# Four one-hot buffers in the count stage, and a group's sums added half by VectorE and half by DMA

**Profiler page.** How to read it: one execution, slowest core, us unless ns; L and a number is a source line. 1 busy time by engine, 2 the same in 40 slices (tenths; PEclk the granted TensorE clock), 3 DMA queues, 4 the chain that set the end, 5 groups by cost and what they waited for, 6 DMA issues and landing times.

```text
span 1288.8 us, 22124 instructions
## 1 busy us (share of the span) xinstructions
PE 1131.4 (88%) x4466; PEld 717.6 (56%) x4535; DVE 870.6 (68%) x2266; ACT 754.3 (59%) x1730; POOL 587.5 (46%) x605
## 2 busy tenths in 40 slices
PE   1889788778789999999977999999999999999955
PEld 0556444444448778778864555555555555555444
DVE  9999966665545422233468888888888888888615
ACT  4455455555551211130047888888889888888634
POOL 2677878871000000000016766666676667766400
PEclk9999899999999999999988999999999999999978
DMA  7221111110001110011054777777777777777722
GB/s 248 59 65 14 13 11 12 11 11 3 0 1 34 42 34 1 1 42 34 16 209 120 176 183 181 178 175 184 172 179 179 182 181 177 181 176 181 152 40 80
DMA packets 49786, 126.88 MB, mean 98 GB/s; under 512 B 10125, under 2 KB 16597, under 8 KB 49485
## 3 DMA queue, kind: packets, MB, share of 16 engines
q0 software_dynamic: 33408, 99.40, 33.9%
q1 hardware_dynamic: 16330, 26.85, 6.2%
HBM read 66.88 MB, written 10.92 MB: 60 GB/s over the span
## 4 chain that ended last, share of the span: by engine, by line
PE 45%; DMA 14%; DVE 13%; issue 13%; POOL 9%; POOLq 2%; ACT 1%; DVEq 1%; ACTq 0%
DMA agg<-sums_sb 14%; PE ps L1287 11%; PE ps L1178 8%; PE ps L1246 8%; PE ps L1251 6%; DVE spread L904 5%; POOL rows L460 4%; POOL hid L503 2%; PE ps L1362 2%; POOL gather_idx L455 2%; PE ps L1197 2%; DVE oh_dst L965 1%; PE ps L1376 1%; PE ps L1375 1%; PE ps L1169 1%
## 5 line engine op out<-in xcount | busy, mean ns | idle before, releaser
L460 POOL DMA_INDIRECT rows<-node_rows,gather_idx x184 | 188.9, 1026 | 81.1 <-issue 41.7
L1362 PE MATMUL ps<-WF,hid 128*128 128x512 f32 x552 | 193.4, 459 | 2.0 <-POOL hid L503 2.0
L1376 PE MATMUL ps<-msg,hot 128*128 128x512 f32 x368 | 187.9, 592 | 0.0
L1375 PE MATMUL ps<-msg,hot 128*128 128x512 f32 x368 | 187.7, 591 | 0.0
L627 ACT ACTIVATE AT_r<-ps 128x512 f32 (+1 forms) x276 | 125.3, 526 | 98.7 <-PE ps L1251 98.7
L725 ACT ACTIVATE msg<-msg,rec 128x128 f32<-128x128 f32 x552 | 178.8, 388 | 1.9 <-DVE msg L1089 1.8
L507 POOL MEMSET agg<- 128x5120 f32 x1 | 4.4, 4365 | 355.2 <-PE ps L1178 355.2
L1246 PE MATMUL ps<-oh_dst,oh_own 128*128 128x512 bf16 (+1 forms) x508 | 115.3, 347 | 47.5 <-DVE oh_dst L965 35.6
L1287 PE MATMUL ps<-GN,AT_r 128*128 128x512 f32 x600 | 143.2, 393 | 3.3 <-DVE GN L887 3.3
L473 POOL DMA_DIRECT2D agg<-sums_sb x92 | 90.1, 979 | 105.9 <-DMA agg<-sums_sb 89.2
L1362 PEld LDWEIGHTS ps<-WF,hid 128*128 128x128 f32 x552 | 105.6, 191 | 43.0 <-issue 30.2
(11 more groups left out here) (215 smaller groups left out, 2028.2 us busy)
## 6 DMA issues: line engine op xcount, KB each, us to landing
agg<-sums_sb POOLq DMA_DIRECT2D x92, 512.0 KB, 4.7
x_in<-in_x SPq DMA_DIRECT2D x18, 256.0 KB, 3.7
raw<-in_L_gnn_Ws_neigh SPq DMA_DIRECT2D x3, 1024.0 KB, 7.1
edge_slots<-pads SPq DMA_DIRECT2D x8, 368.0 KB, 10.0
rec<-edge_slots SPq DMA_DIRECT2D x1, 2944.0 KB, 9.7
rows<-node_rows,gather_idx POOLq DMA_INDIRECT x184, 4.2
node_rows<-TAB SPq DMA_DIRECT2D x10, 256.0 KB, 2.7
out<-X SPq DMA_DIRECT2D x9, 256.0 KB
```

The lines of the kernel that those rows point to most:

```text
L460: pool.indirect_dma_start(out=rows[:, h, k, :], out_offset=None, in_=table[:, :], in_offset=bass.IndirectOffsetOnAxis(ap=gather_idx[:, h, ...
L1362: last = mm(ps[:, 2 + k % 2, :], hid[:, h, h_part, k * P:(k + 1) * P], WF[:, w_part, :, :], start=False, stop=(j == 2))
L1375: mm(ps[:, bank, :], own, msg[:, k, M_SA:M_SA + 4, :], start=first, stop=last_k)
L1376: mm(ps[:, bank + 1, :], own, msg[:, k, M_SA + 4:M_ALL, :], start=first, stop=last_k).then_inc(s["edges_summed"], 1)
```

**Timings so far.**

| what | value |
|---|---|
| time, median of 3 | 1289.55 us (1288.36 to 1290.04) |
| profiled execution, time | 1290.93 us |
| profiled execution, span | 1288.8 us |
| granted TensorE clock, mean | 0.975 |
| busy: PE, VectorE, ScalarE, GpSimd | 1131.4, 870.6, 754.3, 587.5 us |
| count stage, 160 to 380 us: PE, VectorE, ScalarE busy | 177.3, 131.7, 124.6 us |
| edge stage, 690 to 1215 us: PE, VectorE, ScalarE, GpSimd busy | 509.3, 434.7, 453.3, 355.7 us |
| edge stage: GpSimd idle before L473, behind the DMA add before | 75.9 us |
| whole span: ScalarE's L732 (`sums_sb`), count, mean | 92, 1026 ns |
| edge stage: share of the DMA engines, rate | 0.75, 177 GB/s |

**Task.**

```python
# block 0: three layers of mean aggregation
for l in range(3):
    neigh = segment_sum(h[src], dst, num_segments=n) * inv_deg
    h = h @ Ws_self[l] + neigh @ Ws_neigh[l] + bs[l]
    if l != 2:
        h = relu(h)
x = layernorm(x + h)
# block 1: messages on edges (idx_i = src, idx_j = dst), 8 x 128 values of each edge are used
sj, vj = xs[idx_j], xv[idx_j]
W = (shifted_softplus(f_ij @ Wf1 + bf1) @ Wf2 + bf2) * rcut_ij[:, None]
m_s = s2 * W[:, :2 * F]
m_v = (v2.reshape(e, 2 * F, 3) * W[:, 2 * F:4 * F, None]).reshape(e, 6 * F)
agg = segment_sum(x_ij, idx_i, num_segments=n)
...
x = layernorm(x + block1(x))
```

**Change tried.** Count stage: four buffers of one-hots instead of two, in a loop that is unrolled by four; VectorE waits for a group's count matmuls (`group_counted`), not for the adds behind them. PSUM still has two buffers. Edge stage: of each 1024 sums a partition, ScalarE copies the first 512 to SBUF and a DMA adds them to the aggregate; VectorE adds the other 512 from PSUM to the aggregate. Both are placed a group later than the first copy was, and PE waits for both before it overwrites the banks.

```diff
--- before.py
+++ after.py
@@ -51,6 +51,18 @@
         body(2 * i + 3, 1)
     body(groups - 2, 0)
     body(groups - 1, 1)
+
+
+def over_fours(engine, groups, body):
+
+    assert groups % 4 == 0 and groups >= 12
+    for h in range(4):
+        body(h, h)
+    with engine.Fori(0, groups // 4 - 2, 1) as i:
+        for h in range(4):
+            body(4 * i + (4 + h), h)
+    for h in range(4):
+        body(groups - 4 + h, h)
 
 
 def gnn_resnorm(nc, x, src, dst, edge_f, edge_r, edge_w, ws_self, ws_neigh, bs,
@@ -204,8 +216,9 @@
         DEAD_BLOCKS = (head_end - R_AT) // (4 * NP)
 
 
-        oh_dst = at(R_WS, "oh_dst", [P, 2, GT, NP], BF16)
-        oh_own = at(R_WS + 4 * GT * NP, "oh_own", [P, 2, GT, P], BF16)
+        oh_dst = at(R_WS, "oh_dst", [P, 4, GT, NP], BF16)
+        oh_own = at(R_WS + 8 * GT * NP, "oh_own", [P, 4, GT, P], BF16)
+        assert 8 * GT * (NP + P) <= 16 * K * D
 
         COUNT_SLICES = [(a, min(a + 512, NP)) for a in range(0, NP, 512)]
         NS = len(COUNT_SLICES)
@@ -254,7 +267,7 @@
         dots = x_in[:, :, 0:3 * P].rearrange("p u (i f) -> p u i f", i=3)
         assert o <= R_G
 
-        sums_sb = at(R_G + 4 * T * REC, "sums_sb", [P, 2, NA])
+        sums_sb = at(R_G + 4 * T * REC, "sums_sb", [P, 2, NA // 2])
         assert 4 * T * REC + 8 * NA <= 8 * NB * D
 
 
@@ -275,12 +288,12 @@
             "rec_padded", "edge_copied", "norm_sq",
             "norm_ready", "dir_ready", "row_known", "key_ready", "spread_made", "lo_distance", "lo_batch", "placed", "slots_known", "at_zeroed",
             "rec_loaded",
-            "one_hots", "group_summed", "counts_stored", "deg_summed", "inv_ready",
+            "one_hots", "group_counted", "group_summed", "counts_stored", "deg_summed", "inv_ready",
             "many_ready", "h_turned", "ht_hi", "ht_done", "g_ready", "g_hi",
             "g_done", "own_ready", "own_copied", "dense_ready", "mean_ready", "dense_step", "h_ready", "z_ready", "x_turned", "xt_copied", "var_ready", "std_ready", "x1_ready", "table_ready", "table_copied",
-            "table_written", "prep", "staged_f", "f_turned", "ft_copied", "hid_ready", "turns", "pe_turns",
+            "table_written", "prep", "staged_f", "f_turned", "ft_copied", "hid_ready", "turns", "pe_turns", "dve_turns",
             "hid_abs", "hid_exp", "hid_ln", "hid_done", "w_ready", "msg_ready", "dot_step", "dot_begun", "act_turns", "hid_full", "hid_hi", "rec_hi",
-            "va_ready", "edges_summed", "agg_added", "sums_taken", "agg_zeroed", "filter_prep", "idx_copied",
+            "va_ready", "edges_summed", "agg_added", "sums_taken", "rest_added", "agg_zeroed", "filter_prep", "idx_copied",
             "agg_turned", "agg_copied", "s_ready", "s_step", "v_copied", "sv_ready", "o_ready",
             "z_step", "out_ready", "written")}
 
@@ -466,11 +479,11 @@
 
             def add_sums(g, u):
                 n = 2 * g + u
-                b = block_of(nc.gpsimd, two, n, u == 1)
+                b = block_of(nc.gpsimd, two, n, u == 0)
                 pool.wait_ge(s["sums_taken"], n + 1)
                 atleast(pool, s["agg_added"], 16 * n)
                 pool.sem_inc(s["turns"], 1)
-                pool.dma_start(agg[:, bass.ds(b * NA, NA)], sums_sb[:, u, :], accum_op=ALU.add).then_inc(s["agg_added"], 16)
+                pool.dma_start(agg[:, bass.ds(b * NA, NA // 2)], sums_sb[:, u, :], accum_op=ALU.add).then_inc(s["agg_added"], 16)
 
             def edge_group(g, h):
 
@@ -479,17 +492,19 @@
                 if left >= 1:
                     copy_index(g + 1, 1 - h)
                 for k in range(KT):
-                    if k == 2 and not (isinstance(g, int) and g == 0):
-                        add_sums(g - 1, 1)
                     if left >= 1:
                         gather(1 - h, k)
-                    if k == 1 and left >= 2:
-
-                        pool.wait_ge(s["rec_hi"], 2 * (g + 2) + 1)
-                        split_features(g + 2)
-                    if k == 1 and left >= 1:
-                        split_hidden(g + 1, 1 - h)
-                add_sums(g, 0)
+                    if k == 1:
+                        if not (isinstance(g, int) and g == 0):
+                            add_sums(g - 1, 0)
+                        if left >= 2:
+
+                            pool.wait_ge(s["rec_hi"], 2 * (g + 2) + 1)
+                            split_features(g + 2)
+                        if left >= 1:
+                            split_hidden(g + 1, 1 - h)
+                if not (isinstance(g, int) and g == 0):
+                    add_sums(g - 1, 1)
 
             def split_features(g):
                 pool.tensor_tensor(rec_f[:, :, 2:4, 0:NF],
@@ -517,6 +532,7 @@
             split_hidden(0, 0)
             pool.wait_ge(s["agg_zeroed"], 2)
             over_groups(pool, SG, edge_group)
+            add_sums(SG - 1, 0)
             add_sums(SG - 1, 1)
 
 
@@ -620,11 +636,12 @@
             loaded = {}
 
             def store_counts(g, h, counts):
-                b = block_of(nc.scalar, loaded, g, h == 0)
+                b = block_of(nc.scalar, loaded, g, h % 2 == 0)
+                u = h % 2
                 for i, (a, z) in enumerate(COUNT_SLICES):
                     act.wait_ge(s["group_summed"], NS * g + i + 1)
                     act.sem_inc(s["act_turns"], 1)
-                    act.activation(counts[:, bass.ds(b * NP + a, z - a)], psf[:, 1536 * h + a:1536 * h + z], ACT.Copy
+                    act.activation(counts[:, bass.ds(b * NP + a, z - a)], psf[:, 1536 * u + a:1536 * u + z], ACT.Copy
                                    ).then_inc(s["counts_stored"], 1)
 
             too_many = nc.scalar.value_load(many[0:1, 0:1], min_val=0, max_val=1)
@@ -632,9 +649,9 @@
                 act.wait_ge(s["at_zeroed"], NB)
                 for j in range(NB):
                     act.activation(AT[:, j * NP:(j + 1) * NP], iota_n[:, :], ACT.Copy, scale=0.0).then_inc(s["at_zeroed"], 1)
-                over_groups(act, G, lambda g, h: store_counts(g, h, AT))
+                over_fours(act, G, lambda g, h: store_counts(g, h, AT))
             with act.Else():
-                over_groups(act, G, lambda g, h: store_counts(g, h, AT_rounded))
+                over_fours(act, G, lambda g, h: store_counts(g, h, AT_rounded))
             for i in range(2):
                 all_scattered(act, i)
 
@@ -729,25 +746,28 @@
                 n = 2 * g + u
                 act.wait_ge(s["edges_summed"], GT * n + GT)
                 atleast(act, s["agg_added"], 16 * (n - 1))
-                act.activation(sums_sb[:, u, :], psf[:, (4 + 2 * u) * 512:(6 + 2 * u) * 512], ACT.Copy
+                act.activation(sums_sb[:, u, :], ps[:, 4 + 2 * u, :], ACT.Copy
                                ).then_inc(s["sums_taken"], 1)
 
             def group(g, h):
 
                 left = SG - 1 - g if isinstance(g, int) else SG
+                is_first = isinstance(g, int) and g == 0
                 if left >= 1:
                     hid_2(g + 1)
                 direct(g, h, 0)
+                if not is_first:
+                    take_sums(g - 1, 0)
                 if left >= 2:
                     stage_features(g + 2)
                 begin_dot(g, h, 2)
                 direct(g, h, 1)
-                if not (isinstance(g, int) and g == 0):
-                    take_sums(g - 1, 1)
                 if left >= 1:
                     hid_hi(g + 1, 1 - h)
                 begin_dot(g, h, 3)
                 direct(g, h, 2)
+                if not is_first:
+                    take_sums(g - 1, 1)
                 if left >= 2:
                     copy_features(g + 2)
                 if left >= 1:
@@ -755,7 +775,6 @@
                 direct(g, h, 3)
                 if left >= 1:
                     begin_dot(g + 1, 1 - h, 1)
-                take_sums(g, 0)
                 if left >= 2:
                     hid_1(g + 2)
 
@@ -769,6 +788,7 @@
             begin_dot(0, 0, 1)
             hid_1(1)
             over_groups(act, SG, group)
+            take_sums(SG - 1, 0)
             take_sums(SG - 1, 1)
 
 
@@ -957,7 +977,7 @@
             dve.wait_ge(s["slots_known"], 2)
 
             def one_hots(g, h):
-                atleast(dve, s["group_summed"], NS * (g - 1))
+                atleast(dve, s["group_counted"], g - 3)
                 for k in range(GT):
                     t = g * GT + k
                     v.tensor_scalar(oh_own[:, h, k, :], iota_n[:, 0:P], own1[:, bass.ds(t, 1)], None,
@@ -965,7 +985,7 @@
                     v.tensor_scalar(oh_dst[:, h, k, :], iota_n[:, :], dst1[:, bass.ds(t, 1)], None,
                                     ALU.is_equal).then_inc(s["one_hots"], 1)
 
-            over_groups(v, G, one_hots)
+            over_fours(v, G, one_hots)
             v.tensor_scalar(dst_idx[:, :], dst1[:, :], -1.0, 0.0, ALU.add, ALU.max).then_inc(s["slots_known"], 1)
             dve.wait_ge(s["own_copied"], NB)
             all_scattered(dve, 0)
@@ -1106,16 +1126,34 @@
```

(34 more changed lines are left out.)

**Effect.** The kernel needs nearly the same time, 0.41% more.

The changed kernel takes 1294.91 us (median of 7, 1294.04 to 1297.32) against 1289.55 us (median of 7, 1288.16 to 1292.06): ratio 1.0041, 95% interval [1.0029, 1.0054]. It is slower, by 0.4%. Its profiled execution has a span of 1292.3 us.

What follows compares the result with a forecast made beforehand. The prediction took the two one-hot buffers to bound the count stage and PE the edge stage. It summed 1289.5 - 52 (count stage) - 3 (edge stage) = 1234 us, range 1216 to 1258 us.

Steps and rivals of the forecast that it cites:

- 52 us off the count stage: Count stage: with four one-hot buffers, each of 92 groups falls from 2.42 to 1.85 us, all on the chain.
- 3 us off the edge stage: Edge stage: GpSimd's wait shrinks, a little VectorE time comes through; 3 us less, between 14 less and 20 more.
- 60 us of adds on VectorE: Edge stage: 92 adds from PSUM at 685 ns join VectorE's 435 us, about 95% busy, possibly delaying PE's messages.
- mostly off the chain: Edge stage: DMA adds, for which GpSimd waits 75.9 us, and ScalarE's 1026 ns copy halve, mostly without shortening the chain.
- 14 us, PE's visible idle time: Edge stage: PE busy 509 of 525 us; some 14 us idle before its matmuls, 12.2 of them behind GpSimd.
- the two one-hot buffers hold everybody up: Count stage: no engine bounds it; VectorE idles 85.9 us for PE's adds, matmuls wait 30.5 + 9.6 us for one-hots.
- The pace of 1.68 us: Count stage: group-to-group time of PE and of ScalarE's stores where nothing holds them, expected to remain with four buffers.
- 0.17 us a group for the loop: Count stage: allowance for bank hand-over between PE and ScalarE and for the loop, taking 1.68 us to 1.85 us.
- The way to slower: Count stage keeps its pace, VectorE's adds come through whole on the edge chain: about 1300 us; chance of slower 0.04.

**Why the prediction was wrong.**

The forecast was 1234 us, 1216 to 1258, from 52 us off the count stage and 3 us off the edge stage. The kernel took 1294.91 us against 1289.55 us. Of the 61 us between forecast and result, 41 are missing in the count stage and 44 are register loads that the sum did not have; some 25 us go the other way, gained in and behind the edge stage beyond the 3 that were forecast (worked out from the kernel without the loads, which took 40 us less than the kernel before, about 11 of them in the count stage).

**The main cause: VectorE's register load.** For its adds VectorE needs the number of the block to add to, and its sequencer (the part that reads an engine's instructions) reads it from SBUF into a register once a group of the edge stage. In the trace the first add of a group starts 0.8 to 1.1 us after VectorE fell idle, the second at once. With the adds at a fixed place and no such load (half of the sums then end in the wrong block), the kernel took 1250.57 us: the loads cost 44 us, more than all that the change gave. With half of the loads in the loop and computed places it took 1272.42 us, midway. The prediction priced the arithmetic of the adds (685 ns each from a like operation; measured 688 ns) and left out how the add learns its address. That term was missing from the sum, and it is the step that turned the sign of the whole. The kernel without the loads lies inside the forecast range of 1216 to 1258 us, but by luck: there 41 us too many forecast for the count stage meet some 25 us that came unforeseen in and behind the edge stage.

The Trainium skill, "DMA: Bandwidth & Descriptors", section "Latency and other measured facts", puts a floor of about 600 ns under a `tensor_load` and says that the compiler unrolls by four to spread it. The trace has 301 to 614 ns for the load on VectorE, with a median of 452, so most loads lie under that floor and the measured figures decide; the idle time, with the register steps around the load, is 0.94 us. That spreading the load pays agrees with the runs (half the loads, half the loss).

**The adds themselves: right that they fit, wrong about what leaves a loss.** The prediction feared that 60 us of adds on VectorE would come through in part. With the adds (at a fixed place) the kernel took 1250.57 us, without them 1251.65 us. With them VectorE was busy 466 of 480 us in mid-stage, and PE was still never idle. An engine at 97% can be off the path as long as its work comes in time; with another 0.8 to 1.1 us of idle time a group it no longer did, and PE waited 26.7 us for its last message operation.

**The halved copies and DMA adds: called mostly off the chain, in truth worth 24 us in the edge stage.** With VectorE's adds left out (half of the sums are then missing), the groups fell from 11.65 to 11.12 us. The prediction took 14 us, PE's visible idle time, as the most there was to gain, because PE showed 509 of 525 us busy. PE's idle time did go to nothing, but by these traces that is only about 16 of the 24 us (an estimate from 14.1 us idle in 480 before and none after); the rest lies inside what the profile counted as busy. Ends of matmuls are modelled, and the chain of the kernel before did put 14% of its length into the DMA adds. Which of the halved ScalarE copy, the halved DMA and the new places gave it was not separated.

**The count stage: the bound was named wrongly, 52 us forecast, 10.8 us measured.** The prediction said that the two one-hot buffers hold everybody up. With the edge stage as before, two buffers and the old wait, and only the loop unrolled by four, the kernel took 1279.75 us; with four buffers and the same loop 1280.33 us. The buffers are worth nothing: in the kernel before, too, the one-hots of every tile in mid-stage were ready 1.1 us or more before PE used them. What gave the 10 us is one branch fewer in every four groups, by the trace the one of PE's sequencer (218 ns and the steps around it, 0.4 us a time). The prediction read "idle, released by VectorE's one-hots" as a cause; those one-hots were for a later group, and their end was only the last event before PE's sequencer had worked through its branch and its block number. When PE and ScalarE loaded one block number word for four groups instead of two, this idle time went away in front of the groups without a load, with VectorE's work unchanged.

The Trainium skill, "Advanced Engine Details and Errata", section "Control Flow Timing", has about 108 ns for a compare-and-branch. Here it has a median of 56 ns on VectorE and 218 ns on PE, so the measured figures decide on both.

**The pace of 1.68 us was real but only for every second group.** The prediction took PE's pace from two groups at the end of the stage, with no branch between them. There is a load of a block number between them (302 ns, at 376.82 us), but PE still has matmuls queued while it runs. The pace of ScalarE's stores came from the same two groups, and ScalarE waited 0.31 us for PE between them, so something did hold it. The prediction added 0.17 us a group for the loop. In mid-stage every second gap is 1.0 us longer than 1.68 us where it has a load, and 1.5 us longer where it has a branch too.

The way to slower that the prediction named was a count stage held at its old pace by the hand-over between PE and ScalarE, with VectorE's adds whole on the chain: about 1300 us. That is near the time measured, but by chance: the adds cost nothing, and the count stage became 10.8 us shorter.

The missing load and the wrong bound of the count stage are one error: the time that a sequencer spends on loads, register steps and branches is in no busy column, and the sum had no term for it.

**What to carry to other kernels.**

When a change gives an engine work at a computed address, price the register load as a term of its own: here about 1 us each time on VectorE, more than one of the 0.69 us adds that it served; spread it over several uses, or unroll. Where an engine's idle time comes at the same beat as its loop, look at the sequencer's rows of the lines that load registers and branch before buffers are added, and distrust a named releaser when both engines seem to wait for each other. An engine at 97% busy can cost nothing, so ask for what its work is late, not how full it is.

**What the runs showed of the hardware that was not expected.**

- A load of a register from SBUF takes 296 to 363 ns on PE's sequencer and 301 to 614 ns on VectorE's. It costs more than it takes: in one group VectorE stood idle for 0.94 us where the load itself took 0.50 us, as register steps and a check came behind it.
- The branch at the end of a loop takes 218 ns (median) on PE, 56 ns on VectorE and 45 ns on ScalarE.
- A register load can be hidden: one of 302 ns on PE's sequencer, between the last two groups of the count stage before, ran while PE still had matmuls to do, and PE had no idle time.
- VectorE's add of 512 elements from PSUM to SBUF takes 676 ns (median) at a fixed address and 689 ns at a computed one: the computed address costs the engine 13 ns.
